# One unit of the shared expert's gate/up computed in the routing stage of a mixture-of-experts and retention kernel

### Which function is being tuned?

```
xn = layernorm(x)                                  # (2, 512, 256)
q, k, v = xn @ Wq + bq, xn @ Wk + bk, xn @ Wv + bv # 8 heads of 32, chunked retention with decay
scores = softmax(xn @ gate_w.T)                    # 64 experts, the best 6 of each token
routed = sum over the chosen experts e of  w_e * (silu(xn @ Wg_e) * (xn @ Wu_e)) @ Wd_e
sg, su = split(xn @ ws_gate_up.T)                  # shared expert, hidden size 352
shared = (silu(sg) * su) @ ws_down.T
out = x + retention(q, k, v) + routed + shared
```

### Which lines change?

The unit of the first 512 tokens and the first 128 rows of the hidden size is computed in the routing stage: on PE behind k/v chunk 3 and ahead of the 64 small matmuls of the slot lists. Its weights come by a DMA of their own (128 x 4 x 128 words, 256 KB) into `sgu_first`, a part of the weight ring that is still free then; SP issues it ahead of the experts' loads. The gate goes to bank `ps[4]`, the up part to `ps[5]`. ACT applies silu behind the copy of chunk 3, DVE multiplies behind its one-hot tables, and the result stays in `sact_first`, which lies where the first half of `wkv_sb` was. The second half of the slot lists waits for the silu, since it writes bank `ps[4]`. The tail runs five units in place of six, and `shared_down` takes the first piece of chunks 0 to 3 from `sact_first`.

```diff
+        sact_first = wkv_sb[:, 0, :]
...
+        units = ((0, 1), (0, 2), (1, 0), (1, 1), (1, 2))
...
             sp.dma_start(k32[:, P:C32_LATE], c32[:, P:C32_LATE]).then_inc(c32_in, 16)
+
+            sp.dma_start(sgu_first[:], sgu.rearrange("p k (o f) -> p k o f", o=2)[:, :, :, 0:P])\
+                .then_inc(sgu_first_in, 16)
...
                 nc.scalar.copy(kv[:, c, :], ps[c % 4][:]).then_inc(kv_sb, 1)
+                if c == 3:
+                    act_e.wait_ge(wkv_lo_ready, 1)
+                    act_e.wait_ge(first_ps, 1)
+                    nc.scalar.activation(sact_first, ps[4][:], ACT.Silu).then_inc(first_silu, 1)
...
-            for n in range(6):
+            for n, (half, f) in enumerate(units):
                 act_e.wait_ge(sgu_ps, n + 1)
...
             ins.then_inc(hot_ready, 1)
+            dve.wait_ge(first_silu, 1)
+            V.tensor_tensor(sact_first, ps[5][:], sact_first, ALU.mult).then_inc(first_sb, 1)
...
+            pe.wait_ge(sgu_first_in, 16)
+            pe.wait_ge(digits_ready, 1)
+            for o in range(2):
+                for k in range(NG):
+                    ins = mm(ps[4 + o][:], sgu_first[:, k, o, :], xnT[:, k, 0:512], start=(k == 0), stop=(k == NG - 1))
+            ins.then_inc(first_ps, 1)
+
             pe.wait_ge(hot_ready, 2)
...
             kv_chunk(4)
+            pe.wait_ge(first_silu, 1)
             pe.wait_ge(diag_ready, 1)
...
-            for m in range(6):
-                n, f = m // 3, m % 3
+            for m, (n, f) in enumerate(units):
...
+                        part = slice(c * P, (c + 1) * P)
+                        tokens = sact_first[:, part] if f == 0 and c < 4 else sact[0:fw, f, part]
                         mm(ps[4 + c % 2][:, g * P:(g + 1) * P], sdn_sb[0:fw, f, g * P:(g + 1) * P],
-                           sact[0:fw, f, c * P:(c + 1) * P], start=(g == 0 and f == 0), stop=False)
+                           tokens, start=(g == 0 and f == 0), stop=False)
...
+            pe.wait_ge(first_sb, 1)
+            pe.wait_ge(prod_sb, 4)
+            shared_down(0)
             pe.wait_ge(prod_sb, 5)
-            shared_down(0)
-            pe.wait_ge(prod_sb, 6)
             pe.wait_ge(ks_ready, HEADS)
```

More of the change, by code:

```diff
@@ L175, in build @@
         with nc.sbuf_tensor("first_slots", [P, FIRST_LOADS * W1C], f32), \
-                nc.sbuf_tensor("xn_hi", [P, NG, T], f32) as xn_hi, nc.sbuf_tensor("xn_lo0", [P, T], f32) as xn_lo0:
+                nc.sbuf_tensor("xn_hi", [P, NG, T], f32) as xn_hi, nc.sbuf_tensor("xn_lo0", [P, T], f32) as xn_lo0, \
+                nc.sbuf_tensor("sgu_first", [P, NG, 2, P], f32) as sgu_first:
             pass
@@ L237, in build @@
         shared_in = sem("shared_in")
+        sgu_first_in = sem("sgu_first_in")
+        first_ps, first_silu, first_sb = sem("first_ps"), sem("first_silu"), sem("first_sb")
         w_in = [sem(f"w_in{s}") for s in range(RING)]
@@ L656, in _ @@
                     act_e.wait_ge(prod_sb, n - 1)
-                rows_n = P if n % 3 < 2 else FS - 2 * P
+                rows_n = P if f < 2 else FS - 2 * P
                 nc.scalar.activation(stmp[0:rows_n, n % 2, :], ps[(n % 2) * 2][0:rows_n, :], ACT.Silu)\
@@ L974, in _ @@
                 scale_q(g)
-            for n in range(6):
-                rows_n = P if n % 3 < 2 else FS - 2 * P
+            for n, (half, f) in enumerate(units):
+                rows_n = P if f < 2 else FS - 2 * P
                 dve.wait_ge(stmp_sb, n + 1)
-                V.tensor_tensor(sact[0:rows_n, n % 3, (n // 3) * 512:(n // 3 + 1) * 512],
+                V.tensor_tensor(sact[0:rows_n, f, half * 512:(half + 1) * 512],
                                 ps[(n % 2) * 2 + 1][0:rows_n, :], stmp[0:rows_n, n % 2, :],
```

### What did one profiled run look like?

How to read it: one execution, slowest core, us unless ns; L and a number is a source line. 1 busy time by engine, 2 the same in 40 slices (tenths; PEclk the granted TensorE clock), 3 DMA queues, 4 the chain that set the end, 5 groups by cost and what they waited for, 6 DMA issues and landing times.

```text
span 289.0 us, 6718 instructions
## 1 busy us (share of the span) xinstructions
PE 275.3 (95%) x1800; PEld 198.3 (69%) x1800; DVE 175.6 (61%) x513; ACT 158.8 (55%) x409; POOL 189.2 (65%) x177
## 2 busy tenths in 40 slices
PE   8899959899999999999999999999999999979995
PEld 6674756677777777777777777777777554467773
DVE  4839944799766556656655665665777361144352
ACT  1448505667777677677677667677766333201111
POOL 1295754777777777777777777776747419999200
PEclk9959979999999999999999999999999999989999
DMA  6898611898898898989988888899710159750012
GB/s 216 308 382 257 242 54 31 257 331 261 285 294 277 290 305 282 275 301 285 278 296 258 267 282 281 278 273 337 226 58 26 45 198 412 243 168 20 29 33 70
DMA packets 28183, 65.11 MB, mean 225 GB/s; under 512 B 6308, under 2 KB 13756, under 8 KB 28160
## 3 DMA queue, kind: packets, MB, share of 16 engines
q1 hardware_dynamic: 20384, 48.42, 50.8%
q0 software_dynamic: 7776, 16.41, 17.8%
HBM read 59.26 MB, written 11.14 MB: 244 GB/s over the span
## 4 chain that ended last, share of the span: by engine, by line
PE 86%; DVE 9%; DMA 2%; ACT 1%; issue 1%; SPq 0%; DVEq 0%
PE ps_four L1122 27%; PE ps L1151 14%; PE ps L1150 10%; PE ps_four L1214 7%; PE ps_four L1108 5%; PE ps L1132 5%; PE ps L1250 4%; DVE one_hots L741 2%; PE ps_four L1082 2%; PE ps_four L1234 2%; PE ps_four L1048 2%; PE ps L1037 2%; PE ps L1259 2%; DVE one_hots L751 1%; DMA x_slab<-in_x 1%; PE ps L1091 1%
## 5 line engine op out<-in xcount | busy, mean ns | idle before, releaser
L454 POOL DMA_INDIRECT digits<-table,gcol x66 | 69.0, 1046 | 27.4 <-issue 20.2
L460 POOL DMA_INDIRECT picks<-y,scol x66 | 68.1, 1032 | 25.7 <-ACT y L588 16.5
L1122 PE MATMUL ps_four<-w_split,xT_both 128*128 128x352 f32 x396 | 82.2, 342 | 1.4 <-ACT xT_both L569 1.4
L1122 PEld LDWEIGHTS ps_four<-w_split,xT_both 128*128 128x128 f32 x396 | 62.4, 188 | 23.5 <-issue 22.9
L796 DVE TENSOR_TENSOR w_split<-w_ring,w_split 128x704 fp32r<-128x704 f32 x66 | 58.5, 886 | 1.2 <-ACT w_split L563 0.5
L788 DVE SCALAR_TENSOR_TENSOR act<-ps_four,digits,sg 128x176 f32<-128x176 f32 x64 | 25.6, 400 | 51.1 <-ACT sg L575 48.0
L563 ACT CAST w_split<-w_ring 128x704 fp32r<-128x704 f32 x66 | 51.8, 785 | 0.0
L588 ACT COPY y<-ps 128x256 f32<-128x256 f32 x66 | 24.6, 373 | 43.3 <-PE ps L1151 43.3
L1151 PE MATMUL ps<-w_slab,aT 48*128 48x256 f32 x132 | 45.9, 428 | 0.0
L1150 PE MATMUL ps<-w_ring,aT 128*128 128x256 f32 x132 | 39.7, 382 | 0.0
L1151 PEld LDWEIGHTS ps<-w_slab,aT 48*128 48x128 f32 x132 | 19.4, 184 | 21.9 <-issue 21.9
(11 more groups left out here) (165 smaller groups left out, 333.2 us busy)
## 6 DMA issues: line engine op xcount, KB each, us to landing
w_ring<-in_w SPq DMA_DIRECT2D x66, 480.0 KB, 4.0
w_slab<-in_w SPq DMA_DIRECT2D x66, 48.0 KB, 5.1
picked_rows<-picks SPq DMA_DIRECT2D x4, 768.0 KB, 4.4
back_b<-picks SPq DMA_DIRECT2D x4, 768.0 KB, 5.6
digits<-table,gcol POOLq DMA_INDIRECT x66, 4.7
picks<-y,scol POOLq DMA_INDIRECT x66
x_slab<-in_x SPq DMA_DIRECT2D x4, 256.0 KB, 3.3
table<-tab_slab POOLq DMA_DIRECT2D x1, 1024.0 KB, 9.0
```

What stands on the lines that cost most here:

```text
L454: pool.indirect_dma_start(out=rows[:, r, :], out_offset=None, in_=table, in_offset=bass.IndirectOffsetOnAxis(ap=gcol[:, r:r + 1], axis=0), ...
L460: pool.indirect_dma_start(out=picks, out_offset=bass.IndirectOffsetOnAxis(ap=scol[:, k % 8:k % 8 + 1], axis=0), in_=y[:, k % 4, :], in_off ...
L1122: ins = mm(ps[2 + k % 2][:, 0:2 * F], rr(a[:, k % 2, h * P:(h + 1) * P]), rr(b[:, k % (2 if b is w_lo else 4), h * 2 * F:(h + 1) * 2 * F]) ...
```

### How fast was the old version?

| | |
|---|---|
| time, median of 3 runs | 290.29 us (289.41 to 291.33) |
| the profiled execution's own time | 290.86 us |
| its span, first to last instruction | 289.0 us |
| mean granted TensorE clock | 0.975 of full speed |
| busy: PE, DVE, ACT, POOL | 275.3, 175.6, 158.8, 189.2 us |

### What happened to the run time?

New time over old: 0.9851, so faster.

The changed kernel takes 286.53 us in the median of 4 runs (285.11 to 287.07), beside 290.72 us for the kernel before on the same chip (289.41 to 291.33, 4 runs). The ratio is 0.9851 with a 95% interval of 0.9818 to 0.9884: 1.5% faster, 4.2 us by the medians, 3.4 to 5.3 us by the interval. The profiled execution took 286.57 us, its span is 284.7 us, its mean granted clock 0.992 (0.975 before).

A forecast was written before the change was run, and what follows sets the result against it. Bound: the chain through DVE's one-hot tables and PE's 64 small matmuls in routing, and all six shared-expert units in the tail. 3.44 plus 1.12 is 4.56 us off the median 290.29, giving 285.7 us; range 283.9 to 288.2.

The forecast's parts named there:

- The unit in the tail: Shared expert's tail on PE: one unit fewer, same end behind the units, so the whole 3.44 us is gained.
- The hidden work: Routing stage: the new DMA, ACT's silu, DVE's product and PE's new wait fit into slack and cost nothing.
- The small matmuls at full clock: Routing stage, PE: with the hole filled, the 64 small matmuls take 1.92 us in place of 3.41.
- The hole hides 3.07 us of the unit, and 0.37 us stick out: PE's idle time ahead of the small matmuls takes in most of the 3.44 us unit.
- the gain of 1.12 us: Routing stage: small matmuls end at 41.54 in place of 42.66, a lead carried through the expert stage to the tail.
- The total: Whole kernel: 3.44 plus 1.12 gives 4.56 us, for a predicted time of 285.7 us.
- rival B: Tail: the clock fall behind the 1.57 us pause goes too, worth 1.63 us; sum 6.19 us, 284.1 us; chance 0.11.
- Rival A: Routing stage: no clock gain in a typical run, unit sticks out by 0.37 us; 3.07 us gained, 287.2; chance 0.20.
- C: Routing stage: the early unit meets half clock and takes 6.88 us; 0.37 us slower overall, 290.7; chance 0.03.
- D: Tail: something else holds the scores or sums, so only 1.12 us remain, 289.2; chance 0.04.

The follow-up runs named there:

- the tail alone: Against the kernel before: no early unit and no DMA for it, first unit left out, five units in the tail; 287.43 us, ratio 0.9888.
- front-alone: Against the kernel before: early unit added as in the change, but the tail still computes all six units; 289.78 us, ratio 0.9965.

### Why was the prediction right, and where its parts were not?

**The unit in the tail**, 3.44 us: right. Six units took 20.60 us on PE and five take 17.17 (232.64 to 249.81), 3.43 less, and with the tail alone the kernel gained 3.3 us. The scores follow the units at the same distance as before, and neither the scaling of k nor POOL's sums came in between.

**The hidden work**: right. The DMA, ACT's silu, DVE's product and the two new waits cost nothing in the rows above.

**The small matmuls at full clock**, 1.92 us: right in size (1.86), and no profile with a filled hole has the fall there: with the unit or extra matmuls in the hole they took 1.86 to 1.88 us in all eight. But an open hole doesn't always bring it: of five profiles with the hole open two have the fall (3.41 and 2.87 us) and three have none (1.88).

**"The hole hides 3.07 us of the unit, and 0.37 us stick out"**: this is the step that was mis-sized, and with it the gain of 1.12 us. It took one execution's hole for the kernel's. The kernel has at least two kinds of executions. Where the clock falls at the router's matmuls, as in the profile before, the q units run slowly through the time in which PE would wait for the chosen experts, the hole is 2.90 to 2.97 us, and the gain is the forecast's (1.2 us from the same start in the front-alone profile). Where it stays up there, PE waits 3.04 us, the clock falls at the rank matmuls, the k/v chunks come later, the hole is 1.41 us, no fall follows it, and the unit costs 1.79 us (the last three from one pair of profiles). In the median the front alone gave 1.0 us, but that figure holds some of the tail's missing falls too: in its profile they are 1.6 us of 2.3.

**The total** was held up by rival B, to which I gave 0.11, and in that it was luck: in the profiles the tail's clock gave what the routing stage didn't. I kept the tail's fall because the pause and the short matmuls stay the same. They did stay the same, and the fall was missing in both profiles of the changed kernel, worth 1.59 us. In the first pair of profiles the sum is 0.71 lost ahead of the tail's units (231.93 to 232.64), 3.43 and 1.58 won, 4.30 of the 4.3 us between the spans. Rival A was right that the fall at the small matmuls isn't in every execution (it is missing in the tail-alone profile behind a pause of 2.97 us), but its 0.37 us that stick out were 1.79 where the hole was 1.41. C didn't come about, and D is excluded.

What stays open: what decides which fall an execution gets. The same program had other falls in its second profile, so it is not the program alone. With the tail's pause open the fall in the tail is missing in three of five profiles with the early unit and in one of five without it, which suggests that the change moves it away more often than not and doesn't show it.

### What carries over to other kernels?

Work that is moved into an engine's pause is worth what it leaves behind, less what sticks out of the pause, and the pause has to be measured in more than one execution: here it was 2.90 us in one profile and 1.41 in the next. Before a term that rests on the clock is put into a sum, look whether all runs have the same mean clock; if they sort into groups, price the change once for each group. Filling the pauses, with one instruction moved, gave a kernel without a fall in its five runs, and there alone the change could be read cleanly.

### What had not been expected

A cheap instruction can be the slowest of its stage: DVE's sign change of 128 x 8 numbers took 0.17 us in the tail-alone profile, where it began after POOL's subtraction was over, and 1.91 or 1.92 in four others, each time ending within 0.03 us of POOL's. With it the earlier end of the router's matmuls came to nothing.

Matmuls whose results nobody uses, twelve of them (24 instructions) in the pauses, together with that one instruction moved to ACT, made the changed kernel 2.1 to 2.7 us faster (by the ratios, 0.9851 and 0.9872 to 0.9779) and brought its runs closer together, at a mean clock of 1.000.
